# Node rows from x @ W and tanh @ W, normalised copies after them, destination values scanned by chunk

## Chip, cores and metric

The kernel runs on one core of a Trainium2 chip. The metric is device time in microseconds from launch to end; lower is better. The engines are TensorE (PE; its weight loads are PEld), VectorE (DVE), ScalarE (ACT), GpSimd (POOL) and SyncE (SP), which issues plain DMAs. Each engine runs its own instruction stream in order; semaphores tie them together.

## The reference

`x` is [6250, 256] in fp32. Two layers follow each other, both residual.

1. Graph layer: `s = layernorm(x) @ H`, where H is 256x256 made of the small weight by a sign and index table. Over 100,000 edges sorted by destination, `out[dst] += edge_weight * s[src]`. Then a normalisation of each of the 256 columns over all nodes, tanh, and `x2 = x + tanh(...)`.
2. Expert layer on `x3 = layernorm(x2)`: attention over 131,072 random edges plus self loops, whose inputs are 24 values a node: `x3 @ W_gat` (16), and its products with `att_src` (4) and `att_dst` (4). Per destination a softmax over incoming edges (running maximum, exponentials, weighted sums) gives 16 values, a layernorm and a mean over heads give 4 expert scores, the best two of which get softmax weights. Four experts, `gelu(x3 @ W1 + b1) @ W2 + b2`, are computed for every node and summed with these weights. `out = x2 + sum`.

## The kernel before

Nodes lie in 49 tiles of 128 (NT = 49), in seven groups of seven (LOADS = LN = 7). The 24 values a node are a row of the table `tab` and of `node_d` in HBM (W = 24).

**Neighbour loop** (782 steps of 128 edges, L622 on GpSimd, L1487 on TensorE, L727 on ScalarE, L1112 on VectorE). GpSimd gathers 128 source rows a step (L626) into a ring of 32 rows; groups of eight share a semaphore, and a group may be refilled once TensorE is through the one that lay there. TensorE multiplies each step by a weighted one-hot matrix (L1507), VectorE adds the 64-wide result into the accumulator `acc` (L1118). Woven into the same steps: a histogram of destinations (ScalarE makes one-hot pairs, L698 and L699, in bursts of 32 instructions; TensorE multiplies them, L1454), a bitonic sort of the 131,072 expert edges on VectorE (L1022, L1024) with transposes on TensorE, and the product with H for each block of 512 nodes that no further edge touches (L1483), copied back by ScalarE (L718).

**Between the loops.** The last two blocks, their statistics (L1107), the key scan (`last_keys`, L1146), tanh over 13 blocks in place (L747). `gnn` is kept transposed: features on partitions, nodes in columns. For each tile TensorE turns it back (`message`, L1521), VectorE adds x (`residual`, L1183) and takes its moments (L1188, L1207), ScalarE takes the root (`deviation`, L753) and writes the normalised copy `x3` (`normal`, L761), TensorE turns it (`x3_turn`, L1530), ScalarE copies it to `x3T` (L766), and TensorE multiplies it by W (`node_rows`, L1539); a copy of each group's rows to `tab` follows (L772). TensorE's order is one `x3_turn`, one `node_rows` two tiles behind, one `message` ten tiles ahead. SP stores each group of x2 and of rows; GpSimd scatters the four destination values of every tile into `adst_d` at the first edge of its run (L637), and after the last of them fetches `arow` (L642).

**Edge loop.** GpSimd gathers a node row per edge (L652; 784 gathers, 32 to a chunk, in eight half-chunk slots), freed when VectorE has copied them (L1239). SP loads the scattered destination values, `adraw`. VectorE spreads them along each run with four scans over all 1024 columns (L1216), adds a mask (L1220), and then works chunk by chunk (`chunk`, L1227): scores, running maximum, weights (ScalarE's exponentials, L819), sums (L1258, L1261). Beside it TensorE and ScalarE run the experts over 24.5 pairs of tiles (L1561, L791, L1571, L799); from the third pair on ScalarE does one chunk's exponentials after each pair. A tail repairs runs that cross partitions, fetches the sums and combines the experts.

The order of all this is written out by hand: which step of the neighbour loop carries which extra work is computed from constants such as

```
PE_BLOCK, ACT_BLOCK, DVE_BLOCK = SB + 1, SB + 5, SB + 12      # steps after block b is ready
```

with SB = 3 and block b ready at step 74 + 64 b.

Of the kernel before, what the change touches and what calls it, by code (L numbers as in the profile page):

```python
# [64 lines left out]
def gnn_moe(nc, x, src, dst, edge_weight, gnn_w, gnn_gamma, gnn_beta, w_gat, att_src, att_dst, b_gat,  # L65
# [112 lines left out]
    with ctx:  # L178
# [22 lines left out]
        uew = regC[:, 12 * D:12 * D + ROWB * P]  # L201
        w1s = regC[:, 0:NE * KD * FF].rearrange("p (e k f) -> p e k f", e=NE, k=KD)
# [9 lines left out]
        adst = regA[:, H * RUN:2 * H * RUN].rearrange("p (h t) -> p h t", h=H)  # L212
        at = 2 * H * RUN
# [89 lines left out]
        attb = sb("attb", [P, 2, HE])  # L303
        wt = sb("wt", [P, HE])
# [93 lines left out]
        assert rest == [CB - 2, CB - 1]  # L398

# [9 lines left out]
        s_v = sem("s_v")  # L409
        s_idx, s_oh, s_hist, s_sel, s_step, s_acc = [sem(n) for n in ("s_idx", "s_oh", "s_hist", "s_sel", "s_step", "s_acc")]  # L410
# [42 lines left out]
        def _(sp):  # L453
# [87 lines left out]
            sp.wait_ge(s_ads, 16 * NT)  # L541
            sp.dma_start(adraw, adst_d[0:E2, :].rearrange("(p t) h -> p t h", p=P)).then_inc(s_adr, 16)
# [128 lines left out]
        def _(act):  # L671
# [53 lines left out]
            down_turned = {step_down(i) + PE_DOWN: i for i in range(PB)}  # L725
            blocks = {ready(b) + ACT_BLOCK: b for b in woven}
            for k in range(GS):  # L727
                if k in blocks:
                    gnn_copy(blocks[k])
                if k % HSTEP == 0 and k // HSTEP < HB:  # L730
                    histogram(k // HSTEP)
# [12 lines left out]
            for b in range(CB):  # L744
# [24 lines left out]
            def node_copy(g):  # L769

                act.wait_ge(s_tabp, g + 1)
                act.activation(tab[:, g * LN:(g + 1) * LN, :].rearrange("p n w -> p (n w)"), bank[6 + g % 2][:, 0:LN * W],  # L772
                               ACT.Copy).then_inc(s_tab, 1)

            deviation(0)
            for n in range(NT):
# [860 lines left out]
```

## Time and profile before

| | us |
|---|---|
| median of three runs (2419.28 to 2426.38) | 2420.39 |
| the profiled execution | 2429.27 |
| its span | 2427.5 |
| TensorE busy | 1805.8 (74%) |
| GpSimd busy | 1687.0 (69%) |
| ScalarE busy | 1014.9 (42%) |
| VectorE busy | 1002.9 (41%) |

All rows come from the one profiled execution; times in them are microseconds from the start of its span. A busy share is an average over stages. The chain of waits is followed back from the last instruction, at each step to what released it; "issue" in it is time in which an engine waited for nothing that the profile shows. A granted clock of 0.50 is TensorE's lower level of 1.2 GHz, 1.00 the upper one of 2.4 GHz.

### The profile page before, as it was taken

The numbers are of one execution on the slowest core, as the hardware profiler recorded it, in microseconds if no ns is written. First come the engines' busy times: TensorE is split into PE (matmuls) and PEld (weight loads), VectorE is DVE, ScalarE is ACT, GpSimd is POOL, SyncE is SP. The second block draws the span as 40 slices with busy tenths as digits, with TensorE's granted clock in tenths as the row PEclk, the third lists the DMA queues.
The fourth block names the chain that finished last, engine by engine and source line by source line (L and its number), as shares of the span: only waits on it lengthen the run. The fifth ranks groups of instructions, "written<-read, shape, count | busy, mean of one in ns | idle before, by whom it ended". The sixth has DMA issues, their size and how long they took to land.

```text
span 2427.5 us, 31504 instructions
## 1 busy us (share of the span) xinstructions
PE 1805.8 (74%) x8611; PEld 1514.9 (62%) x8611; DVE 1002.9 (41%) x3419; ACT 1014.9 (42%) x3213; POOL 1687.0 (69%) x1684
## 2 busy tenths in 40 slices
PE   1576777877777777775999999989898989860044
PEld 1566667767767766764887777766666766650033
DVE  8555545555555655565520222121212121212275
ACT  5655556656575566403532333322222222220033
POOL 2777777777777777772477777777777777777440
PEclk7555555555555555555579999999998999985577
DMA  8833333333333333344221221221212121211657
GB/s 254 234 94 98 94 96 100 99 97 100 99 99 100 98 98 98 98 118 128 83 62 41 58 57 39 53 57 34 57 34 58 33 58 33 58 42 23 227 189 282
DMA packets 144913, 229.45 MB, mean 95 GB/s; under 512 B 42314, under 2 KB 101465, under 8 KB 144644
## 3 DMA queue, kind: packets, MB, share of 16 engines
q0 software_dynamic: 65856, 112.98, 19.5%
q1 hardware_dynamic: 78916, 114.93, 13.7%
q8 instruction: 47, 0.77, 0.1%
q14 instruction: 94, 0.77, 0.1%
HBM read 166.83 MB, written 60.96 MB: 94 GB/s over the span
## 4 chain that ended last, share of the span: by engine, by line
POOL 64%; issue 20%; PE 6%; DVE 4%; DMA 3%; ACT 2%; POOLq 0%; DVEq 0%; SPq 0%; ACTq 0%
POOL regC L626 31%; POOL grow L652 31%; PE bank L1507 2%; PE bank L1539 1%; ACT regA L681 1%; POOL grow L666 1%; PE bank L1610 1%; PE bank L1530 1%; ACT regB L747 1%; PE bank L1521 1%; DMA regB<-x_d 1%; DMA regC<-x_d,regE 1%; PE bank L1483 0%; DVE iohi L890 0%; DVE regB L1403 0%
## 5 line engine op out<-in xcount | busy, mean ns | idle before, releaser
L626 POOL DMA_INDIRECT regC<-x_d,regE x782 | 814.5, 1042 | 285.7 <-issue 236.9
L652 POOL DMA_INDIRECT grow<-node_d,srt x784 | 760.8, 970 | 239.0 <-issue 239.0
L1507 PE MATMUL bank<-regC 128*128 128x64 f32 x3128 | 667.9, 402 | 312.2 <-DMA regC<-x_d,regE 295.2
L1507 PEld LDWEIGHTS bank<-regC 128*128 128x128 f32 x3128 | 639.9, 311 | 337.2 <-DMA regC<-x_d,regE 311.0
L698 ACT ACTIVATE ol<-iof,sint 128x128 bf16<-128x128 f32 x1024 | 405.3, 396 | 186.9 <-PE bank L1454 169.0
L1561 PE MATMUL bank<-regB,regC 128*128 (+2 forms) x1600 | 394.0, 400 | 63.1 <-ACT ol L791 63.1
L1118 DVE TENSOR_TENSOR regB<-regB,bank 128x128 f32 x782 | 223.9, 286 | 472.1 <-PE bank L1507 466.2
L1561 PEld LDWEIGHTS bank<-regB,regC 128*128 128x128 f32 x1600 | 304.0, 199 | 143.6 <-ACT ol L791 72.2
L1571 PE MATMUL bank<-regC,ol 128*128 128x256 f32 x1568 | 388.0, 391 | 0.5 <-ACT ol L791 0.5
L791 ACT ACTIVATE ol<-bank,b1s 128x256 f32<-128x256 f32 (+1 forms) x400 | 176.8, 476 | 480.3 <-PE bank L1572 470.9
L1571 PEld LDWEIGHTS bank<-regC,ol 128*128 128x128 f32 x1568 | 295.7, 194 | 71.9 <-issue 31.9
L699 ACT ACTIVATE ohf<-iohi,kint 128x50 bf16<-128x50 f32 x1024 | 338.4, 330 | 0.0
L1239 DVE COPY regA<-grow 128x384 f32<-128x384 f32 x50 | 31.9, 639 | 629.3 <-DMA grow<-node_d,srt 626.1
L983 DVE TENSOR_SCALAR regC<-iof,regE 128x64 f32<-128x64 f32 x782 | 258.6, 332 | 4.7 <-issue 4.2
L1572 PE MATMUL bank<-regC,ones 1*128 1x256 f32 x392 | 136.0, 426 | 0.0
L1024 DVE TENSOR_TENSOR srt<-srt 128x512 f32<-128x512 f32 x153 | 105.0, 686 | 0.0
L1022 DVE TENSOR_TENSOR srt<-srt 128x512 f32<-128x512 f32 x153 | 105.0, 686 | 0.0
L637 POOL DMA_INDIRECT adst_d<-tab,sidx x49 | 47.6, 971 | 73.7 <-ACT tab L772 60.6
L1572 PEld LDWEIGHTS bank<-regC,ones 1*128 1x128 f32 x392 | 57.3, 182 | 65.2 <-issue 65.2
L718 ACT ACTIVATE regB<-bank 128x512 f32<-128x512 f32 (+1 forms) x26 | 13.4, 572 | 188.4 <-PE bank L1483 188.4
L819 ACT ACTIVATE ol<-ol 128x128 f32<-128x128 f32 x32 | 10.0, 311 | 195.9 <-DVEq L1251 186.3
L1254 DVE TENSOR_TENSOR ohf<-regA,ol 128x512 f32<-128x512 f32 x25 | 17.4, 697 | 140.6 <-ACT ol L820 140.6
(292 smaller groups left out, 1380.1 us busy)
## 6 DMA issues: line engine op xcount, KB each, us to landing
y_d<-regA SPq DMA_DIRECT2D x49, 512.0 KB, 3.5
regB<-y_d SPq DMA_DIRECT2D x27, 512.0 KB, 6.2
x_d<-regA SPq DMA_DIRECT2D x14, 896.0 KB, 4.1
grow<-node_d,srt POOLq DMA_INDIRECT x784, 2.4
regC<-x_d,regE POOLq DMA_INDIRECT x782
sums_d<-regA SPq DMA_DIRECT2D x32, 384.0 KB, 3.4
regA<-in_x_dram SPq DMA_DIRECT2D x12, 896.0 KB, 11.1
regC<-y_d SPq DMA_DIRECT2D x21, 512.0 KB, 6.6
```

Source lines behind the costliest of these rows:

```text
L626: pool.indirect_dma_start(rows[:, k % RS, :], None, x1_d, bass.IndirectOffsetOnAxis(ap=step_src[:, k:k + 1], axis=0)).then_inc(s_row[g % R ...
L652: pool.indirect_dma_start(gslot(h)[:, t, :], None, node_d, bass.IndirectOffsetOnAxis(ap=srcu[:, h * HT + t:h * HT + t + 1], axis=0)).then_ ...
L698: act.activation(ol[:, h % 2, t, :], iof[:, :], ACT.Sign, bias=lof[:, c:c + 1], scale=1.0)
L699: ins = act.activation(oh[:, h % 2, t, :], iohi[:, :], ACT.Sign, bias=hif[:, c:c + 1], scale=1.0)
L791: act.activation(hh[:, m, 0:T], bank[m][:, 0:T], ACT.Gelu, bias=b1s[:, e, m:m + 1], scale=1.0).then_inc(s_hh, 1)
L983: return dve.tensor_scalar(onehot[:, k % OS, :], iof[:, 0:WN], stcol[:, 1, k:k + 1], stcol[:, 2, k:k + 1], ALU.is_equal, ALU.mult).then_in ...
L1022: dve.tensor_tensor(b[:, :, 0, :], less, more[:, :, ::-1] if flip else more, ALU.min).then_inc(s_so, 1)
L1118: dve.tensor_tensor(acc[:, :, bass.ds(w, WN)], acc[:, :, bass.ds(w, WN)], slot(k).rearrange("p (k n) -> p k n", k=KD), ALU.add).then_inc(s ...
L1507: ins = pe.matmul(slot(k)[:, m * WN:(m + 1) * WN], rows[:, k % RS, m * P:(m + 1) * P], onehot[:, k % OS, :], start=True, stop=True)
L1561: ins = pe.matmul(bank[m][:, 0:T], w1s[:, e, k, m * P:(m + 1) * P], x3T[:, k, bass.ds(i * TB, T)], start=k == 0, stop=k == KD - 1)
L1571: pe.matmul(bank[4 + a][:, 0:D], hh[:, k, a * P:(a + 1) * P], w2s[:, e, k, :], start=k == 0, stop=False)
L1572: ins = pe.matmul(bank[4 + a][:, 0:D], ones[0:1, 0:P], b2s[0:1, e, :], start=False, stop=True)
```

## The change

Layernorm is linear up to its mean and deviation, so `x3 @ W = (x2 @ W - mean * colsum(W)) / deviation`, and `x2 @ W = x @ W + tanh @ W`. The change computes the rows by that form.

- In the neighbour loop TensorE turns each x tile (`tile_turn`), ScalarE copies it two steps later (`tile_copy`), TensorE multiplies it by W four steps after the turn (`tile_product`), and ScalarE copies each group of products into `tab` (`products_copy`). Tiles are seven steps apart. Column sums of W are taken once, at step 40.
- Behind tanh TensorE does `message` and `node_rows` for each tile in turn; `node_rows` reads `gnn` as it lies, with no `x3`. All `x3_turn` follow after the last `message`.
- ScalarE takes the first group's root after six of the 13 tanh blocks, the other roots after the last, then all `normal` and `x3_copy`. `node_copy` goes.
- VectorE's `rows_of_nodes` replaces `scales`: it adds the two products, subtracts mean times column sum, and multiplies by the reciprocal deviation. It stands two tiles into the next group.
- The key scan joins `keys`; the source indices (`sources`) are made in the fourth group, `changes` after the last group. ScalarE's first gelu waits for `changes` (`s_fidx`), SP's load of `adraw` for the last normalised copy (`s_x3`).
- The four scans over 1024 columns and their add become four scans over 32 columns and one add in each chunk, ahead of its wait for rows.

```diff
+        xt = regC[:, at:at + 2 * KD * P].rearrange("p (a k n) -> p a k n", a=2, k=KD)
...
+        CSUM = 40
+        XT, XC, XP = SB, SB + 1, 4
+        def tile_step(n):
+            return ready(n // LN) + PE_BLOCK + 10 + 7 * (n % LN)
+        tiles = {tile_step(n): n for n in range(NT)}
...
             sp.wait_ge(s_ads, 16 * NT)
+            sp.wait_ge(s_x3, NT)
             sp.dma_start(adraw, adst_d[0:E2, :].rearrange("(p t) h -> p t h", p=P)).then_inc(s_adr, 16)
...
+            def tile_copy(n):
+                act.wait_ge(s_xt, n + 1)
+                if n >= 2:
+                    act.wait_ge(s_xw, n - 1)
+                act.activation(xt[:, n % 2, :, :], bank[XT][:, 0:D].rearrange("p (k n) -> p k n", k=KD), ACT.Copy).then_inc(s_xtc, 1)
+            def products_copy(g):
+                act.wait_ge(s_xw, (g + 1) * LN)
+                act.activation(tab[:, g * LN:(g + 1) * LN, :].rearrange("p n w -> p (n w)"), bank[XC][:, 0:LN * W], ACT.Copy).then_inc(s_xwc, 1)
             for k in range(GS):
...
+                if k - 2 in tiles:
+                    tile_copy(tiles[k - 2])
+                if k - XP - 2 in tiles and tiles[k - XP - 2] % LN == LN - 1:
+                    products_copy(tiles[k - XP - 2] // LN)
                 if k % HSTEP == 0 and k // HSTEP < HB:
                     histogram(k // HSTEP)
...
+            for b in range(CB // 2):
+                tanh(b)
+            deviation(0)
+            for b in range(CB // 2, CB):
+                tanh(b)
+            for g in range(1, LOADS):
+                deviation(g)
...
-            deviation(0)
             for n in range(NT):
                 normal(n)
                 if n >= 2:
                     x3_copy(n - 2)
-                if n % LN == LN - 2 and n // LN + 1 < LOADS:
-                    deviation(n // LN + 1)
-                if n % LN == LN - 3 and n >= LN:
-                    node_copy(n // LN - 1)
             x3_copy(NT - 2)
             x3_copy(NT - 1)
-            node_copy(LOADS - 1)
             act.wait_ge(s_x2d, 16 * LOADS)
+            act.wait_ge(s_fidx, 1)
...
-            def scales(g):
+            def rows_of_nodes(g):
                 part = slice(g * LN, (g + 1) * LN)
                 dve.wait_ge(s_sdn, g + 1)
                 v(dve.reciprocal(rs1[:, part], sd1[:, part]))
                 dve.scalar_tensor_tensor(nb1[:, part], mv1[:, part, 0], -1.0, rs1[:, part], ALU.mult, ALU.mult).then_inc(s_rsn, 1)
+                dve.wait_ge(s_xwc, g + 1)
+                dve.wait_ge(s_tabp, g + 1)
+                v.mark(dve.tensor_tensor(tab[:, part, :].rearrange("p n w -> p (n w)"), tab[:, part, :].rearrange("p n w -> p (n w)"),
+                                         bank[6 + g % 2][:, 0:LN * W], ALU.add))
+                v(dve.tensor_tensor(mcs[:, :, :], each(mv1[:, part, 0], W), every(csum[:, :], LN), ALU.mult))
+                v(dve.tensor_tensor(tab[:, part, :], tab[:, part, :], mcs[:, :, :], ALU.subtract))
+                dve.tensor_tensor(tab[:, part, :], tab[:, part, :], each(rs1[:, part], W), ALU.mult).then_inc(s_tab, 1)
...
-                    if n % LN == 1 and g:
-                        scales(g - 1)
+                    if n % LN == 2 and g:
+                        rows_of_nodes(g - 1)
...
-                if g == 0:
-                    changes()
-            scales(LOADS - 1)
+                if g == 3:
+                    sources()
+            rows_of_nodes(LOADS - 1)
+            changes()
...
-            for h in range(H):
-                v.mark(dve.tensor_tensor_scan(adst[:, h, :], keep[:, :], adraw[:, :, h], arow[:, HE + H + h:HE + H + h + 1],
-                                              ALU.mult, ALU.add))
-            v.wait()
-            v.mark(dve.tensor_tensor(adst, adst, every(hold, H), ALU.add))
...
             def chunk(t):
                 j = t % 2
+                tc = bass.ds(t * CH, CH)
+                for h in range(H):
+                    first = arow[:, HE + H + h:HE + H + h + 1] if t == 0 else adc[:, 1 - j, h, CH - 1:CH]
+                    v.mark(dve.tensor_tensor_scan(adc[:, j, h, :], keep[:, tc], adraw[:, tc, h], first, ALU.mult, ALU.add))
+                v.wait()
+                v.mark(dve.tensor_tensor(adh, adc[:, j, :, :], every(hold[:, tc], H), ALU.add))
...
+            def tile_turn(n):
...
+                if n:
+                    pe.wait_ge(s_xtc, n)
+                for m in range(KD):
+                    ins = pe.transpose(bank[XT][:, m * P:(m + 1) * P], xa[:, n, m * P:(m + 1) * P], ident[:, :])
+                ins.then_inc(s_xt, 1)
+            def tile_product(n):
+                pe.wait_ge(s_xtc, n + 1)
+                for k in range(KD):
+                    ins = pe.matmul(bank[XC][:, n % LN * W:(n % LN + 1) * W], xt[:, n % 2, k, :], wg[:, k, :],
+                                    start=k == 0, stop=k == KD - 1)
+                ins.then_inc(s_xw, 1)
             for k in range(GS):
...
+                if k in tiles:
+                    tile_turn(tiles[k])
+                if k - XP in tiles:
+                    tile_product(tiles[k - XP])
...
             def node_rows(n):
                 g = n // LN
-                pe.wait_ge(s_x3c, n + 1)
                 if n % LN == 0 and g >= 2:
                     pe.wait_ge(s_tab, g - 1)
                 for k in range(KD):
-                    ins = pe.matmul(bank[6 + g % 2][:, n % LN * W:(n % LN + 1) * W], x3T[:, k, n * P:(n + 1) * P], wg[:, k, :],
+                    ins = pe.matmul(bank[6 + g % 2][:, n % LN * W:(n % LN + 1) * W], gnn[:, k, n * P:(n + 1) * P], wg[:, k, :],
                                     start=k == 0, stop=k == KD - 1)
...
-            LEAD = LN + 3
-            for n in range(LEAD):
+            for n in range(NT):
                 message(n)
+                node_rows(n)
             for n in range(NT):
                 x3_turn(n)
-                if n >= 2:
-                    node_rows(n - 2)
-                if n + LEAD < NT:
-                    message(n + LEAD)
-            node_rows(NT - 2)
-            node_rows(NT - 1)
```

## Rows read from the trace of the kernel before

**Rows 1.** the page's chain of waits that ended last: its shares by engine.

```profile
POOL 64%; issue 20%; PE 6%; DVE 4%; DMA 3%; ACT 2%; POOLq 0%; DVEq 0%; SPq 0%; ACTq 0%
```

**Rows 2.** the page's costliest groups: count | busy, mean ns | idle before, releaser.

```profile
L626 POOL DMA_INDIRECT regC<-x_d,regE x782 | 814.5, 1042 | 285.7 <-issue 236.9
L652 POOL DMA_INDIRECT grow<-node_d,srt x784 | 760.8, 970 | 239.0 <-issue 239.0
```

**Rows 3.** timeline of GpSimd: start us, us, engine, line, operation [idle before <-releaser].

```profile
1169.69 1.00 POOL L637 DMA_INDIRECT adst_d<-tab,sidx  x1 [46.40 <-ACT tab L772]
...
1246.14 0.96 POOL L652 DMA_INDIRECT grow<-node_d,srt  x1 [0.30 <-issue]
...
1254.90 2.60 POOL L652 DMA_INDIRECT grow<-node_d,srt  x1 [0.30 <-issue]
...
1260.05 1.94 POOL L652 DMA_INDIRECT grow<-node_d,srt  x1 [0.30 <-issue]
...
1264.54 4.22 POOL L652 DMA_INDIRECT grow<-node_d,srt  x1 [0.30 <-issue]
```

**Rows 4.** chain of waits in order of time, 1100 to 1270: start us, us, what.

```profile
1133.29 17.85 ACT regB L747 x26
1151.16 1.28 ACT L753
...
1166.23 0.43 PE bank L1530 x2
1166.66 0.68 PE bank L1539 x4
1167.34 0.49 PE bank L1521 x2
```

**Rows 5.** windows: us, busy (count) of PE, PEld, DVE, ACT, POOL, PEclk, DMA share, GB/s.

```profile
600.00:900.00 300.00, 227.91 (x1308) 208.53 (x1307) 166.04 (x541) 182.73 (x667) 231.87 (x224) 0.56 0.34 99
1190.00:1233.00 43.00, 41.23 (x205) 40.10 (x205) 16.40 (x64) 23.07 (x59) 25.13 (x26) 0.50 0.28 74
```

**Rows 6.** waits of ScalarE, 60 to 1105: us in total, times, longest.

```profile
ACT ol L698 <- PE bank L1454: 169.0, 34, 10.9
```

**Rows 7.** timeline of VectorE, columns as in rows 3.

```profile
1129.11 1.63 DVE L1107 BATCH_NORM_STATS2 stb<-regB 128x6 f32<-128x512 f32 x4 [2.92 <-ACT regB L718]
...
1132.68 2.29 DVE L1146 TENSOR_TENSOR_SCAN srt<-regE,srt 128x1024 f32<-128x1024 f32 x1
...
1160.21 0.58 DVE L1207 BATCH_NORM_AGGREGATE mv<-ohf 128x2 f32<-128x6 f32 x7
...
1254.40 9.08 DVE L1216 TENSOR_TENSOR_SCAN regA<-sint,arow,regA 128x1024 f32<-128x1024 f32 x4 [32.93 <-DMA regA<-adst_d]
1263.51 4.42 DVE L1220 TENSOR_TENSOR regA<-regA,regE 128x4096 f32<-128x4096 f32 x1
...
1341.31 0.63 DVE L1239 COPY regA<-grow 128x384 f32<-128x384 f32 x1 [0.22 <-DVE last L1264]
```

**Rows 8.** timeline of TensorE, columns as in rows 3.

```profile
1134.87 5.65 PE L1521 MATMUL bank<-ident,regB 128*128 128x128 f32 x20 [6.09 <-ACT regB L747]
```

**Rows 9.** groups by shape, 1105 to 1260: columns as in rows 2.

```profile
L637 POOL DMA_INDIRECT adst_d<-tab,sidx x49 | 47.6, 971 | 73.7 <-ACT tab L772 60.6 <-issue 12.8 <-DMA node_d<-tab 0.3
...
L1183 DVE TENSOR_TENSOR regA<-regA,bank 128x256 f32<-128x256 f32 x49 | 20.3, 418 | 32.3 <-PE bank L1521 32.2
...
L1188 DVE BATCH_NORM_STATS2 ohf<-regA 128x6 f32<-128x256 f32 x49 | 20.0, 419 | 0.0
```

**Rows 10.** groups of VectorE by shape, 1290 to 2245: columns as in rows 2.

```profile
L1246 DVE TENSOR_TENSOR_SCAN ol<-kint,last,ol 128x32 f32<-128x32 f32 x96 | 19.5, 266 | 0.8
...
L1242 DVE TENSOR_TENSOR ol<-regA 128x128 f32<-128x128 f32 x24 | 7.0, 292 | 3.5
```

**Rows 11.** timeline of ScalarE, columns as in rows 3.

```profile
1221.69 0.59 ACT L761 ACTIVATE regE<-regA,nb,rs 128x256 f32<-128x256 f32 x1
...
1222.45 0.60 ACT L761 ACTIVATE regE<-regA,nb,rs 128x256 f32<-128x256 f32 x1
```

More of the change, by code:

```diff
@@ L201, in gnn_moe @@
         uew = regC[:, 12 * D:12 * D + ROWB * P]
+        at = RS * D + OS * WN + NT * 6
+        xt = regC[:, at:at + 2 * KD * P].rearrange("p (a k n) -> p a k n", a=2, k=KD)
+        assert at + 2 * KD * P <= RC
         w1s = regC[:, 0:NE * KD * FF].rearrange("p (e k f) -> p e k f", e=NE, k=KD)
@@ L211, in gnn_moe @@
         adraw = regA[:, 0:H * RUN].rearrange("p (t h) -> p t h", h=H)
-        adst = regA[:, H * RUN:2 * H * RUN].rearrange("p (h t) -> p h t", h=H)
-        at = 2 * H * RUN
+        adc = regA[:, H * RUN:H * RUN + 2 * H * CH].rearrange("p (a h t) -> p a h t", a=2, h=H)
+        adh = regA[:, H * RUN + 2 * H * CH:H * RUN + 3 * H * CH].rearrange("p (h t) -> p h t", h=H)
+        at = H * RUN + 3 * H * CH
         yo = regA[:, at:at + 2 * NE * D].rearrange("p (a e d) -> p a e d", a=2, e=NE)
@@ L303, in gnn_moe @@
         attb = sb("attb", [P, 2, HE])
+        csum = sb("csum", [P, W])
+        mcs = sb("mcs", [P, LN, W])
         wt = sb("wt", [P, HE])
@@ L398, in gnn_moe @@
         assert rest == [CB - 2, CB - 1]
+        XT, XC, XP = SB, SB + 1, 4
+        def tile_step(n):
+            return ready(n // LN) + PE_BLOCK + 10 + 7 * (n % LN)
+        assert tile_step(LN) - tile_step(LN - 1) > 14 and tile_step(LN - 1) + XP + 2 < ready(1) + PE_BLOCK and LOADS < CB - 2
+        tiles = {tile_step(n): n for n in range(NT)}
         s_fill = sem("s_fill")
@@ L409, in gnn_moe @@
         s_v = sem("s_v")
+        s_wg, s_cs, s_xt, s_xtc, s_xw, s_xwc = [sem(n) for n in ("s_wg", "s_cs", "s_xt", "s_xtc", "s_xw", "s_xwc")]
         s_idx, s_oh, s_hist, s_sel, s_step, s_acc = [sem(n) for n in ("s_idx", "s_oh", "s_hist", "s_sel", "s_step", "s_acc")]
@@ L725, in _, with sums_copy @@
             down_turned = {step_down(i) + PE_DOWN: i for i in range(PB)}
+            def sums_copy():
+                act.wait_ge(s_cs, 1)
+                act.activation(csum[:, :], bank[XC][:, 0:W], ACT.Copy).then_inc(s_cs, 1)
+            def tile_copy(n):
[6 more added lines that the diff above has]
+                act.activation(tab[:, g * LN:(g + 1) * LN, :].rearrange("p n w -> p (n w)"), bank[XC][:, 0:LN * W], ACT.Copy).then_inc(s_xwc, 1)
             blocks = {ready(b) + ACT_BLOCK: b for b in woven}
@@ L743, in _, with tanh @@
             act.wait_ge(s_bnr, 1)
-            for b in range(CB):
+            def tanh(b):
                 for m in range(KD):
@@ L1009, in _ @@
                                         AX.X, ALU.add))
+            dve.sem_inc(s_wg, 1)
             regs = [dve.alloc_register(f"win{s}") for s in range(HS)]
@@ L1240, in chunk @@
                     dve.sem_inc(s_gfree, 1)
-                tc = bass.ds(t * CH, CH)
-                v(dve.tensor_tensor(sc[:, :, :], hc[:, HE:HE + H, :], adst[:, :, tc], ALU.add))
+                v(dve.tensor_tensor(sc[:, :, :], hc[:, HE:HE + H, :], adh, ALU.add))
                 v(dve.scalar_tensor_tensor(sc[:, :, :], sc[:, :, :], 0.2, sc[:, :, :], ALU.mult, ALU.max))
@@ L1478, in gnn_block @@
                     pe.wait_ge(s_ham, 64)
+                    pe.wait_ge(s_cs, 2)
                 elif b < CB - 1:
                     pe.wait_ge(s_bc, b)
+                    pe.wait_ge(s_xtc, min(b * LN, NT))
+                    pe.wait_ge(s_xwc, min(b, LOADS))
                 for m in range(KD):
@@ L1485, in gnn_block, with column_sums @@
                 ins.then_inc(s_bo, 1)
-            for k in range(GS):
+            def column_sums():
+                pe.wait_ge(s_wg, 1)
+                for k in range(KD):
+                    ins = pe.matmul(bank[XC][:, 0:W], ones[:, :], wg[:, k, :], start=k == 0, stop=k == KD - 1)
+                ins.then_inc(s_cs, 1)
+            def tile_turn(n):
+                if n == 0:
+                    pe.wait_ge(s_xr, 16 * (LOADS + 1))
+                if n % LN == 0:
+                    pe.wait_ge(s_bc, n // LN + 1)
+                if n:
[5 more added lines that the diff above has]
+                pe.wait_ge(s_xtc, n + 1)
+                for k in range(KD):
+                    ins = pe.matmul(bank[XC][:, n % LN * W:(n % LN + 1) * W], xt[:, n % 2, k, :], wg[:, k, :],
+                                    start=k == 0, stop=k == KD - 1)
+                ins.then_inc(s_xw, 1)
+            for k in range(GS):
+                if k == CSUM:
+                    column_sums()
+                if k in tiles:
+                    tile_turn(tiles[k])
+                if k - XP in tiles:
+                    tile_product(tiles[k - XP])
                 if k in up:
```

10 lines of the change are left out of this document (4 added, 6 removed).

## The prediction, made before the change was run

> **What bounds the kernel now.** I read the chain of waits first. GpSimd and the pauses between its issues hold 84% of it, and the next engine 6% [rows 1]. The costliest groups say why: 782 gathers of L626 and 784 of L652, each about 0.95 to 1.04 us of GpSimd plus 0.30 us of issue [rows 2]. So there are two long GpSimd stretches. Between them, from 1169.69 - 46.4 = 1123.3, GpSimd waits 46.4 us for the first seven tiles' node rows, scatters 49 tiles in groups of seven, and starts L652 at 1246.14 [rows 3]. In that stretch the chain alternates on TensorE between the turn of the normalised tile, the W products and the message turn: 0.43 + 0.68 + 0.49 = 1.60 us a tile [rows 4], at the granted clock 0.50, the lower level of 1.2 GHz [rows 5]. What the change is worth is what it does to 1246.14, and to the pace of L652 after it; the two long stretches are the cover of what is added.
>
> **The neighbour loop (x @ W).** Added: 49 tiles of two transposes (0.49 us) and W products (0.68 us), 1.17 us of TensorE each at the same clock [rows 4], one ScalarE copy a tile, seven product copies, one column sum. A step of the loop costs GpSimd (814.5 + 236.9) / 782 = 1.34 us [rows 2], so 64 steps, in which seven tiles fall, take 86 us. TensorE is busy 227.91 of 300 us there [rows 5], 65 us of the 86; with 8.2 more it has 74. It stays under GpSimd, and the ring of 32 rows lets it fall 16 steps behind before a gather waits. ScalarE spends 169.0 us of the loop waiting for TensorE's histograms [rows 6], so it has room for seven copies in 86 us. The tiles end at step 514 of 782, so nothing of it is left at the end. Cost 0; without that cover it is the slower rival below.
>
> **Up to tanh.** The key scan of 2.29 us moves from behind the batch statistics (L1146 in [rows 7]) to ahead of the last `bn_stats`. There VectorE idles 2.92 us for ScalarE's copy (L1107 in [rows 7]): hidden, margin 0.3 us with its two tiny copies. Tanh starts at 1133.29 as before [rows 4], the first message turn at 1134.87 [rows 8].
>
> **The node loop.** TensorE now does message and tanh @ W, 0.49 + 0.68 = 1.17 us a tile, and is through at 1134.9 + 49 x 1.17 = 1192. VectorE needs at most 0.42 + 0.42 a tile [rows 9], overlapping, plus for each seven tiles 0.58 for the aggregates (L1207 in [rows 7]) and the new `rows_of_nodes`: two tiny ones and four of 128x168, which lie between 0.29 (128x128) and 0.42 us (128x256) [rows 9, 10]; I take 1.9 us with their waits. That is at most 8.4 us a group, TensorE 8.2, GpSimd's seven scatters 7 x (0.971 + 0.30) = 8.9 [rows 9]. So the scatters become the bound, from whenever the first group is ready:
> - tile 6's residual, statistics and aggregates end near 1143.8; ScalarE has done six tanh blocks (17.85 / 13 = 1.37 each [rows 4]) at 1141.5, waits, loads the table (1.28 [rows 4]) and takes the root: 1145.4.
> - `rows_of_nodes(0)` stands behind tile 9's residual, 1146.8, ends 1148.7; the scatters start about 1149.5, not 1169.7.
> - The second root needs another table load for tanh, seven tanh blocks and a load back: 1157.9; rows ready 1159.8, GpSimd free at 1158.4. It loses 2.2 us and goes on at 1160.6.
> - 42 more scatters at 1.27: 1214. The last group's table is ready near 1197, 8 us before it is wanted, its store 2.2 us later.
>
> Beside the scatters VectorE now runs short instructions with two SBUF inputs (7 x 3 x 0.33 = 7 us in `rows_of_nodes`, about 1 in `changes`). How much they hold GpSimd is not seen for these: nothing at the low end, all 8 us at the high end. The large scans held it 0.59 of their time (next part), a chunk's short ones hardly; I take 3 us. With 1.3 for `arow` the first L652 gather comes at 1218.5: **27.6 us earlier**.
>
> **The scans of destination values.** Four scans in 9.08 us and an add of 4.42 us, 13.5 us, go (L1216 and L1220 in [rows 7]). While they ran, five gathers took 1254.90 to 1264.54 + 4.22 + 0.30 = 1269.06, 14.2 us, where five at 0.95 + 0.30 take 6.3 [rows 3]: each waited for the scan in progress to end. That returns **7.9 us**. The Trainium skill (SBUF — State Buffer, Who interferes with whom) says that an instruction with two SBUF inputs contends with GpSimd's reads, but infers that it leaves descriptor generation alone, as that needs the write port. By it these 7.9 us would stay (rival 5); the trace disagrees with that inference, and the sum goes by the trace.
> In their place each of 25 chunks gets four scans of 128x32 and one add, 4 x 0.2 (their mean of 0.27 overlaps) + 0.29 = 1.1 us [rows 10]. On VectorE it is hidden: it waits for gathered rows in nearly every chunk, and the scan needs none of them. On GpSimd it can cost 0 to 27 us (25 x 1.1, all held). Nearest are the chunk's own short instructions: 784 x (0.970 - 0.95) - 7.9 = 8 us over all chunks, 0.3 us each, from instructions that take several times the new 1.1 us [rows 2, 3]; so I take **1 us lost**.
>
> **Table loads.** Splitting tanh around the first root adds two loads of 1.28 us [rows 4]; they are in the times above. The Trainium skill (ScalarE: Activation LUTs, Table sets) advises the opposite, batching by set, and its examples price a load at about 2.7 us. At that price the second root would be some 4 us later and the forecast 2390; the trace's 1.28 us disagrees and is used. In rows: with the loads batched the first root would stand behind all of tanh, at 1152.7 instead of 1145.4 [rows 4].
>
> **Normalised copies behind it.** ScalarE starts them after the last root, near 1196, at 0.75 us a tile [rows 11]: 49 end at 1233, x3T a little later. The experts started at 1233 before, so they start at the same time within 3 us. SP's reload of the destination values now waits for the last normalised copy, 1233; chunk 0's 32 rows are there at 1218.5 + 32 x 1.25 = 1258, so it has 25 us to land; behind it in SP's queue are only stores of y, due a turn later. L652 now runs further ahead of the experts: its half 10 needs chunk 1's first copy, at 1341.31 (L1239 in [rows 7]), and issues at 1218.5 + 160 x 1.25 = 1418: 77 us to spare. `changes` ends near 1204, well ahead of the first gelu, which now waits for it.
>
> **Sum.** 27.6 + 7.9 - 1 = 34.5 us. The profiled execution took 2429.27 (span 2427.5), so 2394.8 in its terms; it lies 8.9 above the median 2420.39, and against that median the forecast is **2386**.
>
> **Rivals.**
> 1. *TensorE keeps the old pace* of 1.60 us a tile because the chain of message and residual sets it and not the number of matmuls. For it: the old loop's TensorE was 41.23 of 43 us busy [rows 5] with little idle to gain. Against: one of three pairs is gone. Then it ends at 1213, the last table at 1218, the gathers start at 1228: gain 18 + 7.9 - 1 = 25, 2396.
> 2. *The chunked scans hold the gathers* as the long ones did, all 1.1 us in 25 chunks: 34.5 + 1 - 27 = 8, 2412. For it: [rows 3]. Against: the chunk's other scans of this shape hardly show in the mean of L652.
> 3. *Slower: TensorE's order in the neighbour loop.* A tile's product waits for ScalarE's copy, which stands behind a burst of 32 histogram instructions, and all later steps wait behind the product. It decides from (86 - 74) / 7 = 1.8 us of stall a tile; at 3 us the loop grows by 7 x 7 x 1.2 = 59 us, 2420 + 59 - 34 = 2445. For it: both engines work in order, and one burst is long against a step. Against: copy and product lie two and four steps behind the transposes, and it was ScalarE that waited for TensorE [rows 6].
> 4. *The change does not reach the end*: experts or reload come late and the gathers stand at their ring. It decides from 77 us of lateness; at 112 the whole gain is gone, 2420. Nothing above makes them later than 3 us.
> 5. *The five slow gathers have another cause*, such as the start of L652 itself, and come again: gain 34.5 - 7.9 = 26.6, 2394. Against: their pitch is that of the scans, (1264.54 - 1260.05) / 2 = 2.25 us against 9.08 / 4 = 2.27 [rows 3, 7]. The skill's inference on the port, named above, would give this.
>
> **Chances.** Forecast 0.70, rival 1 0.10, rival 2 0.06, rival 3 0.06, rival 4 0.03, rival 5 0.05. The forecast's own range is 2379 (scatters without a gap or a hold: 33 + 8) to 2396. The range for 8 in 10 adds the spread of the runs (2419.28 to 2426.38) and part of rival 2: 2374 to 2404. Faster by over 0.3% (7 us, about what can be told from no change): forecast, rivals 1 and 5, most of rival 2: 0.90; within 0.3%: 0.04; slower: 0.06.
>
> **What would show it.** Right: first scatter near 1150, scatters in one run with one gap, first L652 near 1218, no stretched gathers at chunk 0, GpSimd free of L626 and its index row at 1123 as before, experts near 1234. Wrong: waits of L626 for TensorE (rival 3); node loop on TensorE past 1200 (rival 1); one gather a chunk over 2 us (rival 2); L652 waiting for VectorE's `s_gfree` (rival 4).

## The result, and the profile after

The changed kernel takes 2364.78 us (median of 4 runs, 2361.89 to 2370.71) against 2420.48 us of the kernel before: ratio 0.9775, 95% interval 0.9759 to 0.979. The gain is 55.7 us where 34.5 were forecast, and the time lies below the whole range. The mechanism forecast for the node loop and the scans was there; one step that was priced at nothing, the tiles' work in the neighbour loop, made the kernel 20 us faster.

The page of the changed kernel, its chain shares and costliest GpSimd groups (they answer [rows 1, 2]; L643 was L626, L669 was L652, L654 was L637):

```profile
POOL 55%; issue 18%; PE 16%; DVE 4%; DMA 3%; ACT 2%; SPq 0%; DVEq 0%; POOLq 0%; ACTq 0%
...
L643 POOL DMA_INDIRECT regC<-x_d,regE x782 | 791.4, 1012 | 285.4 <-issue 232.1
L669 POOL DMA_INDIRECT grow<-node_d,srt x784 | 751.2, 958 | 238.9 <-issue 238.6
...
L654 POOL DMA_INDIRECT adst_d<-tab,sidx x49 | 48.5, 990 | 41.2 <-DVE tab L1241 26.8
```

Both long gather groups have the same count as before and are shorter: L643 by 23.1 us, L669 by 9.6. The first of these was not in the forecast. GpSimd's timeline around the node loop (it answers [rows 3]):

```profile
1089.45 0.95 POOL L643 DMA_INDIRECT regC<-x_d,regE  x1 [0.30 <-issue]
1099.02 0.98 POOL L648 IOTA regE<- 128x1024 int32 x1 [8.62 <-DVEq L1172]
1125.90 1.00 POOL L654 DMA_INDIRECT adst_d<-tab,sidx  x1 [25.90 <-DVE tab L1241]
...
1135.51 0.97 POOL L654 DMA_INDIRECT adst_d<-tab,sidx  x1 [0.95 <-DVE tab L1241]
...
1191.27 0.96 POOL L669 DMA_INDIRECT grow<-node_d,srt  x1 [0.30 <-issue]
1192.54 0.94 POOL L669 DMA_INDIRECT grow<-node_d,srt  x1 [0.30 <-issue]
```

The neighbour loop's last gather ends at 1090.4 (1113.9 before). From there to the first edge gather it is 100.9 us; the forecast has 1218.5 - 1113.9 = 104.6. The scatters run in one piece with a single pause, and no gather is stretched at the start of the edge loop. TensorE, then ScalarE, then VectorE in that stretch (they answer [rows 4, 8]):

```profile
1111.52 0.69 PE L1604 MATMUL bank<-ident,regB 128*128 128x128 f32 x2 [6.01 <-ACT regB L788]
...
1112.71 0.67 PE L1604 MATMUL bank<-ident,regB 128*128 128x128 f32 x2
...
1113.88 0.67 PE L1604 MATMUL bank<-ident,regB 128*128 128x128 f32 x2
```

```profile
1118.53 1.28 ACT L794 ACT_TABLE_LOAD   x1
1121.01 0.30 ACT L794 ACTIVATE sd<-mv,eps 128x7 f32<-128x7 f32 x1 [1.19 <-DVE mv L1254]
1121.33 1.28 ACT L788 ACT_TABLE_LOAD   x1
...
1133.28 0.30 ACT L794 ACTIVATE sd<-mv,eps 128x7 f32<-128x7 f32 x1
```

```profile
1123.78 0.33 DVE L1237 TENSOR_TENSOR tab<-tab,bank 128x168 f32<-128x168 f32 x1
...
1124.75 0.33 DVE L1241 TENSOR_TENSOR tab<-tab,rs 128x168 f32<-128x168 f32 x1
```

A tile costs TensorE 1.17 us, as worked out. The loads cost 1.28 us each. The two roots lie 12.3 us apart (12.5 forecast), and each 128x168 instruction of `rows_of_nodes` takes 0.33 us, between the two bounds.

**Where the neighbour loop got shorter.** GpSimd in three stretches of the loop, gathers alone: the stretch, its length, busy time (count), TensorE's granted clock, DMA share, GB/s. The middle stretch is the one in which tiles are worked on. First the kernel before, then the changed one:

```profile
61.00:178.00 117.00, 91.20 (x85) 0.50 0.61 167
178.00:750.00 572.00, 443.03 (x424) 0.56 0.34 98
750.00:1090.00 340.00, 262.26 (x256) 0.56 0.35 102
```

```profile
61.00:178.00 117.00, 91.36 (x85) 0.50 0.61 166
178.00:750.00 572.00, 438.26 (x440) 0.57 0.35 102
750.00:1090.00 340.00, 261.40 (x259) 0.55 0.36 104
```

A gather that nothing disturbs takes 0.945 us. In the middle stretch the mean was 443.03 / 424 = 1.045 us and is now 0.996; outside it nearly nothing changed. What the gathers take beyond 0.945 us each, added up, I call the excess; it is summed from rows printed to 0.01 us and good to about 1 us. Over the 782 gathers it was 75.5 us and is 53.4; in steps 88 to 519, which carry the tiles, 44.5 and 24.0. So the gathers became faster in the very steps that carry TensorE's added work.

### The profile page after: what moved, and what is told of

It reads as the page before. It is cut to its first block, busy times and chain, and to the rows that moved or that the text cites. A ratio compares the mean times of both kernels' runs of the same rounds, so it can differ in the third digit from the quotient of the medians.

```text
span 2362.6 us, 32367 instructions
## 1 busy us (share of the span) xinstructions
PE 1849.7 (78%) x8909; PEld 1549.3 (66%) x8909; DVE 1024.0 (43%) x3567; ACT 1024.4 (43%) x3265; POOL 1655.4 (70%) x1684
## 3 DMA queue, kind: packets, MB, share of 16 engines
q1 hardware_dynamic: 78916, 114.93, 14.1%
## 4 chain that ended last, share of the span: by engine, by line
POOL 55%; issue 18%; PE 16%; DVE 4%; DMA 3%; ACT 2%; SPq 0%; DVEq 0%; POOLq 0%; ACTq 0%
POOL regC L643 28%; POOL grow L669 27%; PE bank L1590 4%; PE bank L1637 3%; PE bank L1647 2%; DMA regC<-x_d,regE 1%; PE bank L1621 1%; PE bank L1613 1%; PE bank L1686 1%; PE bank L1604 1%; ACT regA L698 1%; POOL grow L683 1%; DMA regB<-x_d 1%; PE bank L1648 1%; PE bank L1533 0%
## 5 line engine op out<-in xcount | busy, mean ns | idle before, releaser
L643 POOL DMA_INDIRECT regC<-x_d,regE x782 | 791.4, 1012 | 285.4 <-issue 232.1
L669 POOL DMA_INDIRECT grow<-node_d,srt x784 | 751.2, 958 | 238.9 <-issue 238.6
L715 ACT ACTIVATE ol<-iof,sint 128x128 bf16<-128x128 f32 x1024 | 400.2, 391 | 61.3 <-PE bank L1501 60.1
L1637 PE MATMUL bank<-regB,regC 128*128 (+2 forms) x1600 | 385.6, 393 | 32.6 <-ACT ol L829 32.0
L1637 PEld LDWEIGHTS bank<-regB,regC 128*128 128x128 f32 x1600 | 298.7, 196 | 111.6 <-ACT ol L829 41.1
L716 ACT ACTIVATE ohf<-iohi,kint 128x50 bf16<-128x50 f32 x1024 | 333.5, 326 | 0.0
L1301 DVE TENSOR_TENSOR ohf<-regA,ol 128x512 f32<-128x512 f32 x25 | 17.5, 698 | 322.3 <-ACT ol L858 322.3
L1063 DVE TENSOR_TENSOR srt<-srt 128x512 f32<-128x512 f32 x153 | 104.6, 684 | 0.0
L654 POOL DMA_INDIRECT adst_d<-tab,sidx x49 | 48.5, 990 | 41.2 <-DVE tab L1241 26.8
## 6 DMA issues: line engine op xcount, KB each, us to landing
regA<-in_x_dram SPq DMA_DIRECT2D x12, 896.0 KB, 11.2
```

The costliest lines, as they stand in the source:

```text
L643: pool.indirect_dma_start(rows[:, k % RS, :], None, x1_d, bass.IndirectOffsetOnAxis(ap=step_src[:, k:k + 1], axis=0)).then_inc(s_row[g % R ...
L669: pool.indirect_dma_start(gslot(h)[:, t, :], None, node_d, bass.IndirectOffsetOnAxis(ap=srcu[:, h * HT + t:h * HT + t + 1], axis=0)).then_ ...
L715: act.activation(ol[:, h % 2, t, :], iof[:, :], ACT.Sign, bias=lof[:, c:c + 1], scale=1.0)
L716: ins = act.activation(oh[:, h % 2, t, :], iohi[:, :], ACT.Sign, bias=hif[:, c:c + 1], scale=1.0)
L1637: ins = pe.matmul(bank[m][:, 0:T], w1s[:, e, k, m * P:(m + 1) * P], x3T[:, k, bass.ds(i * TB, T)], start=k == 0, stop=k == KD - 1)
```

## The experiments

**What holds a gather.** The traces suggest a cause. In the kernel before, GpSimd's gathers and, in the second fence, VectorE's sort instructions (L1022, L1024: two inputs in SBUF, 0.69 us; other VectorE instructions of the stretch are left out):

```profile
273.84 0.94 POOL L626 DMA_INDIRECT regC<-x_d,regE  x1 [0.31 <-issue]
275.09 1.28 POOL L626 DMA_INDIRECT regC<-x_d,regE  x1 [0.30 <-issue]
276.67 1.20 POOL L626 DMA_INDIRECT regC<-x_d,regE  x1 [0.30 <-issue]
278.18 1.21 POOL L626 DMA_INDIRECT regC<-x_d,regE  x1 [0.30 <-issue]
279.69 1.21 POOL L626 DMA_INDIRECT regC<-x_d,regE  x1 [0.31 <-issue]
281.21 0.95 POOL L626 DMA_INDIRECT regC<-x_d,regE  x1 [0.30 <-issue]
```

```profile
274.86 0.69 DVE L1024 TENSOR_TENSOR srt<-srt 128x512 f32<-128x512 f32 x1
...
276.37 0.68 DVE L1022 TENSOR_TENSOR srt<-srt 128x512 f32<-128x512 f32 x1
...
277.88 0.69 DVE L1024 TENSOR_TENSOR srt<-srt 128x512 f32<-128x512 f32 x1
...
279.39 0.69 DVE L1022 TENSOR_TENSOR srt<-srt 128x512 f32<-128x512 f32 x1
```

Take the second pair: the gather that starts at 276.67 meets a sort instruction in progress, which ends at 277.05. It then runs the rest of its usual time, 277.05 + 0.945 - 0.15 = 277.85, and is seen to end at 277.87. Of 194 gathers of this loop over 1.03 us, 190 end as this sum says from a sort instruction's end, to within 0.05 us.

A sort instruction that starts after the gather costs it nothing: of the 140 that start while a gather of this loop runs, none holds it. Nor does just any VectorE instruction hold one. Over all twelve profiles, a gather that starts at least 0.05 us into a sort instruction, 0.20 us or more before its end, is held in 1637 of 1637 cases; with the add into `acc` (one input in PSUM) in its place in 0 of 166, with the one-hot in 0 of 494.

The four held gathers above follow each other at 1.51 to 1.58 us: the held gather has taken the pitch of the sort, and so meets the next sort instruction as well. An undisturbed gather with its issue takes 1.25 us; at a pitch of 1.71 us the hold is then 1.71 - 1.25 = 0.46 us each time. Counted over the loop of the kernel before, by the time since the sort instruction before it: at 1.7 us 126 of 128 sort instructions hold a gather (55.6 us in all), at 1.5 us 33 of 39 (8.3 us), at 2.4 us none of 25. The sort is issued every second step, so the length of the steps sets this pitch.

*Theory A, rhythm*: TensorE's added instructions change the spacing of steps, and so how many sort instructions catch a gather. *Theory B*: the gain of the loop has another cause, or belongs to the rest of the change.

All results (median; ratio to the kernel before, with its interval; excess in steps 0 to 87, 88 to 519, 520 to 781; end of the loop's last gather, both from the profiled execution):

| kernel | us | ratio | excess, us | loop ends |
|---|---|---|---|---|
| before | 2420.4 | | 11.8 + 44.5 + 19.2 | 1113.9 |
| changed | 2364.8 | 0.9775 [0.9759, 0.979] | 11.9 + 24.0 + 17.5 | 1090.4 |
| changed, no tile work | 2388.4 | 0.9847 [0.9817, 0.9877] | 12.0 + 42.0 + 19.3 | 1110.1 |
| before + tile work | 2403.6 | 0.9909 [0.9881, 0.9937] | 12.0 + 22.8 + 21.6 | 1093.0 |
| before + its TensorE part | 2400.6 | 0.9898 [0.9871, 0.9926] | 12.7 + 19.9 + 19.4 | 1090.4 |
| before, sort first | 2411.0 | 0.9943 [0.9926, 0.996] | 10.5 + 34.4 + 16.6 | 1098.2 |
| before, chunked scans | 2416.8 | 0.9971 [0.9952, 0.999] | 12.3 + 42.5 + 20.0 | 1111.7 |
| before, sort in pairs | 2390.6 | 0.9876 [0.9839, 0.9914] | 8.2 + 25.6 + 9.1 | 1079.8 |
| changed, sort in pairs | 2361.0 | 0.9748 [0.9713, 0.9784] | 5.0 + 29.8 + 14.1 | 1085.6 |
| changed, longer steps | 2346.7 | 0.9691 [0.9656, 0.9727] | 4.5 + 23.7 + 9.6 | 1074.6 |
| the same, sort first | 2345.8 | 0.9671 [0.9649, 0.9693] | 5.3 + 18.8 + 8.3 | 1069.1 |
| changed, all steps longer | 2355.1 | 0.9708 [0.9684, 0.9731] | 3.9 + 23.7 + 10.1 | 1075.8 |

The kernel before took 2424 to 2426 us as the median beside the experiments.

**1. The changed kernel without the tiles' work in the loop** (its node rows lack x @ W; the waits for that work go too).

```diff
-        tiles = {tile_step(n): n for n in range(NT)}
+        tiles = {}
...
```

> The changed kernel without the tile work in the neighbour loop: no turn, copy or product of x there, so the node rows lack x @ W. All between the loops and behind them stays. Theory A (rhythm): TensorE's added instructions change the spacing of the loop's steps, and with it how many sort instructions of VectorE hold a gather. Then the loop goes back: the gathers of steps 64 to 575 lose about 52 us over 0.945 each instead of 30, the loop ends 15 to 23 us later, and the time is 2380 to 2388. Theory B (not the tile work: code placement, or spread between executions): the loop stays, 2362 to 2369.

Measured: 35.7 us under the kernel before on the same chip (2424.05), 20 us short of the gain of the whole change. The loop's excess is back near that of the kernel before.

**2. The kernel before with the tiles' work alone**, its results unused. TensorE's lines; ScalarE's copies come with them.

```diff
...
+                if k in tiles:
+                    tile_turn(tiles[k])
+                if k - XP in tiles:
+                    tile_product(tiles[k - XP])
```

> The kernel before with only the tile work added to its neighbour loop (turn, copy, product, copy of products); the products are overwritten unused. My forecast put this part at 0: 2420. Theory A: 15 to 23 us faster, 2397 to 2405, all of it in the gathers of steps 64 to 575. Theory B: 2417 to 2424.

Measured: 20.5 us faster with more work. 35.7 + 20.5 = 56.2, the whole gain of 55.7: the two parts add up. So the loop's gain comes from the tiles' work and not from the rest of the change, as Theory B has it; that it comes by the rhythm is for the next experiments to show.

**3. Only TensorE's part of it**: turns and products as in 2, no ScalarE copies (the products take x as it lies).

> As the run before, but only TensorE's part: two transposes of the x tile and two matmuls of 24 columns at the same steps, reading x directly, no ScalarE copies and no semaphores to ScalarE; the results are unused. Theory A: TensorE's spacing alone does it, so the time is within 5 us of the run before, 2397 to 2407. If ScalarE's copies or the waits on them do it, 2415 to 2424.

Measured: 23.4 us faster. TensorE's instructions alone do it, and the pitches have moved: 90 sort instructions of this loop come at 1.7 us (75 hold a gather, 32.6 us in all) where 128 did, and 23 come at 2.0 us (2 hold) where 2 did. Gathers of the three stretches, columns as above; the middle one has the mean 437.66 / 441 = 0.992 us:

```profile
61.00:178.00 117.00, 91.22 (x85) 0.50 0.60 165
178.00:750.00 572.00, 437.66 (x441) 0.57 0.35 102
750.00:1090.00 340.00, 261.87 (x257) 0.57 0.35 103
```

**4. The kernel before with the sort instruction ahead of the one-hot's** in each step: the same instructions and steps, another place within the step.

```diff
-                if k + OS < GS:
-                    weighted(k + OS)
                 if k >= S0 and (k - S0) % 2 == 0:
                     next(sorter, None)
+                if k + OS < GS:
+                    weighted(k + OS)
```

> The kernel before with the sort instruction of a step issued ahead of the one-hot of a later step, 0.2 to 0.33 us earlier; the pitch of two steps between sort instructions stays. Theory A in its sharp form: the gathers lock to that pitch (two steps are 1.70 us, a held gather and its issue 1.40 + 0.30), whatever the offset, so nothing moves: 2412 to 2428. Rival: the offset within the step decides, and the loop's excess of 76 us changes by 10 us or more either way.

Measured: 13 us faster. Where the text on record expects nothing to move, it missed: at the same pitch of 1.7 us 125 of 128 sort instructions still hold a gather, but each for 0.36 us instead of 0.44. The holds that follow a hold are as long as before (0.46 us in both, 72 and 68 of them); the first of a row falls from 0.42 to 0.25 us. So the pitch decides whether one hold follows another and how long it is, and the place within the step how long the first one is.

**5. The kernel before with the chunked scans alone.**

```diff
-            for h in range(H):
-                v.mark(dve.tensor_tensor_scan(adst[:, h, :], keep[:, :], adraw[:, :, h], ...
...
+                for h in range(H):
+                    first = arow[:, HE + H + h:HE + H + h + 1] if t == 0 else adc[:, 1 - j, h, CH - 1:CH]
+                    v.mark(dve.tensor_tensor_scan(adc[:, j, h, :], keep[:, tc], adraw[:, tc, h], first, ...
...
```

> The kernel before with one part of the change alone: the destination scans and the sum with hold made chunk by chunk in the edge loop instead of in one piece ahead of it. The prediction's terms price it alone: 7.9 us back from the five gathers that the long scans hold, 1 us lost to the chunked ones, 6.9 us in all, so 2410 to 2415 us if the kernel before takes 2417 to 2422. Rival, chunked scans hold a gather in each chunk: the same or up to 20 us slower, 2420 to 2440. Rival, the five slow gathers have another cause than the long scans: they stay at 1.4 to 4.2 us each, and the time stays within 2 us of the kernel before.

Measured: 8.2 us faster (2416.8 against 2425.0). The edge gathers as a group:

```profile
L653 POOL DMA_INDIRECT grow<-node_d,srt x784 | 749.6, 956 | 238.9 <-issue 238.9
```

11.2 us less than in [rows 2]. The excess of the first 32 of them, chunk 0, is 0.4 us here and 8.2 in the kernel before: the five slow gathers were the long scans' doing, and they account for 7.8 of the 11.2 us.

**6 and 7. The sort's instructions at steps 0 and 3 of each four** instead of every second one, as many over the same steps, in both kernels.

```diff
-                if k >= S0 and (k - S0) % 2 == 0:
+                if k >= S0 and (k - S0) % 4 in (0, 3):
```

> The kernel before with the same one edit: sort instructions at steps 0 and 3 of each four instead of every second one. Lock theory: its loop excess of 76 us over 0.945 us per gather falls to 25 to 40, so 35 to 50 us are won and it takes 2372 to 2388 us, a gain at least as large as that of the tiles' TensorE work (20 us) without any of it. Rival, amount and not spacing: 2417 to 2424 us.

> The changed kernel with one edit: the sort's VectorE instructions are issued at steps 0 and 3 of each four instead of every second step, the same number of them over the same steps. Lock theory (a gather is held when a sort instruction is running about 0.15 us after the gather starts, and goes on when that instruction ends; held gathers then follow at the sort's own pitch, so that each hold is the pitch less 1.25 us, and a pitch over about 1.9 us frees the gather): the pitch now alternates between one step and three, some 0.85 and 2.6 us, no gather keeps in step with it, and the loop's excess over 0.945 us per gather falls from 59 us to about 30 to 40, so the last gather of the loop ends 20 to 30 us earlier and the kernel takes 2335 to 2347 us. Rival, the holds come from the amount of VectorE work and not its spacing: the same number of instructions holds the same time, 2362 to 2369 us.

Measured: the kernel before gains 34.4 us (2425.0 to 2390.6) by this edit of one expression, just under the 35 to 50 expected; the excess falls from 75.5 to 42.9 us. On the changed kernel, where 20 to 30 us were expected, it comes out 4 us lower, which the intervals of the two ratios don't tell from nothing: excess 53.4 to 48.9. It gained 10 us outside the tiles' steps and lost 6 within them. That the spacing counts and not the amount is shown by the first. In the second the short half of the alternation, about 1.0 us, catches a gather too (34 of 90 sort instructions, 18.1 us), and the tiles' work had already taken 20 us of the excess.

**8. The changed kernel with a useless transpose in each of 300 steps outside the stretch of the tiles.**

```diff
                 pe.wait_ge(s_acc, k + 1)
+                if k < 84 or 520 <= k < 736:
+                    pe.transpose(bank[k % SB][:, 2 * P:3 * P], ident[:, :], ident[:, :])
```

> The changed kernel with one TensorE transpose of 128 columns added to each of the 300 steps that carry no tile (steps 0 to 83 and 520 to 735); its result is overwritten unread. Lock theory: the added instruction lengthens the step from about 0.85 to 1.05 us and so the pitch of the sort from 1.7 to 2.1 us, past the 1.9 us from which a sort instruction no longer catches the gather; the excess of these steps falls from some 24 us to under 12 and the kernel takes 2350 to 2358 us, though TensorE has more to do. Rival, added TensorE work only costs or is hidden: 2362 to 2385 us.

Measured: 18 us faster than the changed kernel, and the intervals of the two ratios don't meet. The excess falls from 29.4 to 14.1 us in steps 0 to 87 and 520 to 781, which hold the transposes, and stays at 23.7 in the others; the loop ends 15.8 us earlier, by just what the gathers lose (53.4 - 37.8 = 15.6). Gathers of the three stretches, and then GpSimd and VectorE's sort instructions near 982 us:

```profile
61.00:178.00 117.00, 89.52 (x91) 0.50 0.64 172
178.00:750.00 572.00, 438.28 (x440) 0.57 0.36 102
750.00:1090.00 340.00, 247.88 (x253) 0.62 0.37 107
```

```profile
982.43 1.10 POOL L643 DMA_INDIRECT regC<-x_d,regE  x1 [0.30 <-issue]
983.84 0.95 POOL L643 DMA_INDIRECT regC<-x_d,regE  x1 [0.30 <-issue]
985.09 0.95 POOL L643 DMA_INDIRECT regC<-x_d,regE  x1 [0.30 <-issue]
```

```profile
982.04 0.68 DVE L1061 TENSOR_TENSOR srt<-srt 128x512 f32<-128x512 f32 x1
...
983.99 0.68 DVE L1063 TENSOR_TENSOR srt<-srt 128x512 f32<-128x512 f32 x1
...
985.88 0.69 DVE L1061 TENSOR_TENSOR srt<-srt 128x512 f32<-128x512 f32 x1
```

The pitch is 1.9 us here, and the gathers at 983.84 and 985.09 pass free. Counted over this loop: 36 sort instructions come at 1.7 us, where the changed kernel has 87, and 23 of them hold a gather (9.5 us in all); 81 come at 1.9 to 2.0 us, where it has 32, and 26 hold, for 4.6 us in all.

**9. The same with the sort instruction first.**

> The changed kernel with two edits together: the added transpose in the 300 steps that carry no tile (the run before it measured this one alone: excess of the loop's gathers over 0.945 us down from 53.4 to 37.8 us, 2347 us), and the sort's VectorE instruction ahead of the one-hot's in each step (alone, on the kernel before, it took 15.7 us off the loop). Theory: a hold depends on where in a gather a sort instruction starts and at which pitch, so both edits act, though not by their sum, since each acts on the same holds: excess 25 to 36 us and 2335 to 2347 us. Rival, at the longer pitch the order of the two VectorE instructions matters no more: 2345 to 2350 us. Rival, the new place puts the sort into the part of the gather where it is caught: excess over 38 us and 2350 us or more.

Measured: excess 32.4 us, in the range of the theory; the time of 2345.8 us can't be told from that of 8. This is the best version found, level with 8.

**10. The added transpose in the tiles' steps too** (the condition of 8 becomes `k < 736`).

> The changed kernel with the added transpose in steps 0 to 735, those that carry tiles too. Lock theory: the tiles' steps still hold 23.7 us in the profile of the kernel with the transpose in the tile-free steps alone, because the steps between two tiles keep a pitch of about 1.7 us there; lengthened too, they go to 2.0 to 2.2 and hold 10 to 16 us, so the kernel takes 2334 to 2342 us. Rival, TensorE becomes the bound: it is busy 250 of 300 us in the tiles' stretch, the transposes add about 0.2 us to each of 432 steps (86 us against some 90 us that are free), gathers then wait for TensorE and the kernel takes 2350 to 2390 us.

Measured: both expectations missed. Gathers don't wait for TensorE:

```profile
POOL regC L643 <- PE bank L1592: 6.1, 20, 0.3
```

6.1 us in 20 waits of the length of an issue. But the excess of the tiles' steps stays at 23.7 us. The 39 sort instructions that come at 1.6 to 1.7 us in these steps of 8 (26 hold, 10.5 us) are all but gone; instead 33 come at 1.5 us (22 hold, 5.3 us; 24 in 8), 41 at 1.9 to 2.0 (7 hold, 3.1 us; 28 in 8) and 51 at 2.3 to 2.9 (26 hold, 7.7 us; 31 with 8 holds and 1.5 us in 8).

So a longer pitch is not free as such. Over the loops of all twelve profiles 773 of 855 sort instructions hold a gather at 1.7 us, 31 of 237 at 2.0, 5 of 263 at 2.4 to 2.5, but 65 of 97 at 2.7 to 2.9, and then 3 of 88 at 3.5 to 3.8 and 20 of 39 at 3.9 to 4.1: a pitch somewhat above twice or three times the 1.25 us of a gather and its issue catches again. The lock theory on record, by which a pitch over about 1.9 us is free, has this wrong. That does not cover the 16 at 2.3 us, 7 of which hold. Why part of the steps came out shorter than expected was not settled; from 300 to 600 us the granted clock is 0.66 instead of 0.59 in 8, which may have shortened them.

The median lies 8 us above that of 8, though the intervals of the two ratios overlap; of the difference the profiled executions show 1.2 us in the loop and 6.4 behind it, whose cause was not tried.

## Why the prediction was wrong

**The step that failed** is "The neighbour loop (x @ W)", "Cost 0". Its reasons held: TensorE has room, GpSimd waits for it 5.8 us in 19 waits no longer than an issue, and TensorE waits for ScalarE's copies 11.4 us in 6:

```profile
POOL regC L643 <- PE bank L1590: 5.8, 19, 0.3
...
PE bank L1560 <- ACT regC L753: 11.4, 6, 3.5
```

What failed is that the cost was bounded from above alone. The loop's gathers stood in [rows 2] with a mean of 1042 ns, while an undisturbed one takes 945: 782 x 0.097 = 76 us lay there in the open, on the engine that bounds the kernel, and were taken as the gather's price. The second half of the same prediction says what holds a gather, a VectorE instruction with two SBUF inputs, and the loop's VectorE runs 306 of them. Whatever alters the spacing of the steps could move those 76 us either way. With the tiles' work alone the kernel gained 20.5 us (experiment 2), and the excess fell by 19.

**The middle** (27.6 us) was right in mechanism and, against the execution that it was read from, 4 us too small (132.3 - 100.9 = 31.4). Its terms by measurement: scatters start 26.9 us after the index row of L648 (27.2 forecast), the pause for the second root costs 0.65 us beyond an issue (2.2 forecast), holds of the scatters 0.9 us (3 forecast); so 100.9 us from loop to edge loop instead of 104.6. But the base was off: the profiled execution of the kernel before spends 132.3 us there, five experiments with the same middle 124.9 to 125.9. So about 7 of the 9 us by which that execution lies above its median sat in this very stretch. The forecast worked a gain out in that longer execution and took it off the median; between usual runs the middle gives 125 - 101 = 24 us, 3 to 4 less than the 27.6.

**The scans** (7.9 - 1 = 6.9 us): the 7.9 us were right. Over all profiles the excess of chunk 0's gathers is 7.7 to 8.5 us with long scans (five kernels) and 0 to 0.4 with chunked ones (seven). The edge gathers as a whole take 757.3 to 764.8 us (mean 761.6) and 748.7 to 754.4 (mean 750.9), 10.7 us apart; the other 2.5 us lie within the spread of the later chunks, whose excess is 9.2 to 16.8 us with long scans and 8.8 to 14.1 with chunked ones. No cost of the chunked scans shows, so the 1 us has no run behind it. What the later chunks lose was put down to the chunk's short instructions, and more than half of that is one of them, the copy of the gathered rows, though it has a single input: in the kernel before 17 holds by it make up 7.1 of 12.2 us. GpSimd, then VectorE:

```profile
1598.67 1.36 POOL L652 DMA_INDIRECT grow<-node_d,srt  x1 [0.30 <-issue]
```

```profile
1598.57 0.63 DVE L1239 COPY regA<-grow 128x384 f32<-128x384 f32 x1 [11.20 <-DMA grow<-node_d,srt]
```

Here the Trainium skill (SBUF — State Buffer, Who interferes with whom) infers that `tensor_tensor` with two SBUF inputs leaves descriptor generation alone, and the prediction read from it that these gathers would not be held. But the same section says that an instruction with two SBUF inputs contends with a GpSimd instruction that reads SBUF, and the gathers read their indices there (`regE` and `srt` in the rows). The trace agrees with that rule as far as held gathers go: 190 of them end as it would have it, and without the long scans (experiment 5) the five slow ones are gone. Whether a held gather waits to read its indices or to generate descriptors no run here tells, so the inference stays open, and the prediction's "the trace disagrees" goes further than the rows.

**The sum.** In the terms of usual runs: loop 1111.9 (three kernels without tiles' work and with the sort as it was) - 1091.7 (the changed kernel and experiment 2) = 20.2, middle 24.2, edge gathers 10.7: 55.1 us of the measured 55.7. The part that the forecast priced, alone on the chip, gives 35.7 (experiment 1) against 34.5. That they agree so well is luck in part: the middle was taken 3.4 us too large by these terms, the edge gathers 3.8 too small.

**The rivals.** 1 fell: 1.17 us a tile. 2 and 5 fell: experiment 5. 3, the slower one: TensorE waits for the copies 11.4 us in 6 waits over the whole loop, far below 1.8 us a tile. 4 fell: L669 waits for VectorE 0.3 us. Not one of the five had the neighbour loop getting faster, so the range could not hold it.

## What to carry to other kernels

Before an edit that adds work to a bound engine's loop is priced at nothing, compare the mean of the bounding instruction with its undisturbed value: the difference times the count is what spacing alone costs by now, and what the edit can win or add to. Where one engine holds another until the end of an instruction, a regular pitch between the two can lock, so try a different order or pitch of the disturbing instruction first; it costs one expression (34 us here). And work out a gain in the stretches of several profiles if they are to be had, not of one whose time lies above its median.

## What the runs showed of the hardware

- An indirect gather on GpSimd that starts while certain VectorE instructions are in progress waits for that instruction's end: 0.945 us become mostly 1.2 to 1.4 beside a sort instruction of 0.69 us and 4.22 us beside the add of 4.42 us, both with two SBUF inputs, and up to 1.41 beside a copy of 0.63 us with one (128x384). The add with an input in PSUM and the one-hot of 64 columns held none (0 of 166, 0 of 494). A sort instruction that starts during a gather costs it nothing (0 of 140).
- A held gather takes the pitch of the instruction that holds it, and the next is caught as well: 126 of 128 at 1.7 us, none of 25 at 2.4 us. Somewhat above twice the 1.25 us of a gather and its issue it is caught again: 65 of 97 at 2.7 to 2.9 us.
- Adding TensorE work that nobody reads made the kernel 18 us faster: of its sort instructions 36 instead of 87 came at a pitch of 1.7 us, and 81 instead of 32 at 1.9 to 2.0.
- With the transpose in all steps TensorE's granted clock from 300 to 600 us was 0.66, against 0.59 with it in the steps without tiles, at the same busy time (257 and 256 us) and with 1728 matrix instructions instead of 1502. Both are means between its two levels of 0.50 (1.2 GHz) and 1.00 (2.4 GHz).
